# Four tiles' edges packed one behind the other in 17 chunks instead of 18 chunks in a graph kernel

## The edit

The edges of a group's four tiles lie one behind the other without a gap, in 17 chunks of 128. A tile may lie in a fixed span of chunks (0 to 4, 3 to 8, 7 to 12, 11 to 16), so there are 23 pairs of tile and chunk. The group is gathered by 17 indirect DMAs instead of 18; everything made for each pair is made 23 times instead of 20, and the turned matrices are copied in six batches instead of five. The start of a tile now includes the edges of the tiles before it, which three more small matmuls add up, and the flag tests that every tile lies in its span. The diff, cut to its core:

```diff
-FULL = 4
-CAP = FULL * P + P // 2
-CH = FULL + 1
-NE = UT * FULL + UT // 2
+NE = 17
+SPAN = [(0, 5), (3, 9), (7, 13), (11, 17)]
+PAIRS = [(k, e) for k in range(UT) for e in range(*SPAN[k])]
+NPAIR = len(PAIRS)
+WIDE = max(hi - lo for lo, hi in SPAN)
+BATCHES = -(-NPAIR // UT)
...
+TINY = 1.0e-30
...
-        mtmp, keyb = scratch[:, 0:CH * P], scratch[:, 0:GW]
+        scratch = take(max(GW, NE * SLOTS))
+        keyb = scratch[:, 0:GW]
+        mtmp = scratch.bitcast(BF16)[:, 0:WIDE * P]
...
-        def chunk(k, c):
-
-            return k * FULL + c if c < FULL else UT * FULL + k // 2
-
         def tiles_of_chunk(e):
-            return [(k, c) for k in range(UT) for c in range(CH) if chunk(k, c) == e]
+            return [k for k, c in PAIRS if c == e]
...
-                pe.matmul(ps[:, OWN_BANK, BASE_AT:BASE_AT + UT], below, deg4, start=True, stop=True).then_inc(base_mm, 1)
+                pe.matmul(ps[:, OWN_BANK, BASE_AT:BASE_AT + UT], below, deg4, start=True, stop=False)
+                for k in range(UT - 1):
+                    mm = pe.matmul(ps[:, OWN_BANK, BASE_AT:BASE_AT + UT], ones, degz[:, k:k + UT],
+                                   start=False, stop=(k == UT - 2))
+                mm.then_inc(base_mm, 1)
...
-                    for c in range(FULL):
-                        e = k * FULL + c
-                        for r in range(2):
-                            mm = pe.matmul(ps[:, ROWS_BANK, e * LW:(e + 1) * LW], mf[g % 2][:, k, c * P:(c + 1) * P], lstb[:, r, k, :],
-                                           start=(r == 0), stop=(r == 1))
-                    if k % 2 == 1:
-
-                        e = UT * FULL + k // 2
-                        for j in range(4):
-                            mm = pe.matmul(ps[:, ROWS_BANK, e * LW:(e + 1) * LW], mf[g % 2][:, k - 1 + j // 2, FULL * P:CH * P],
-                                           lstb[:, j % 2, k - 1 + j // 2, :], start=(j == 0), stop=(j == 3))
+                    for e in range(NE):
+                        tiles = tiles_of_chunk(e)
+                        if tiles[-1] != k:
+                            continue
+                        for i, t in enumerate(tiles):
+                            at = PAIRS.index((t, e)) * P
+                            for r in range(2):
+                                mm = pe.matmul(ps[:, ROWS_BANK, e * LW:(e + 1) * LW], mf[g % 2][:, at:at + P], lstb[:, r, t, :],
+                                               start=(r == 0 and i == 0), stop=(r == 1 and i == len(tiles) - 1))
...
-                for k in range(UT):
-                    for c in range(CH):
-                        mm = pe.matmul(ps[:, bank, k * SLOTS * 3:(k + 1) * SLOTS * 3], rows[:, k * CH + c, :],
-                                       qv[:, chunk(k, c), :, :].rearrange("p s r -> p (s r)"),
-                                       start=(c == 0), stop=(c == CH - 1))
+                for j, (k, e) in enumerate(PAIRS):
+                    mm = pe.matmul(ps[:, bank, k * SLOTS * 3:(k + 1) * SLOTS * 3], rows[:, j, :],
+                                   qv[:, e, :, :].rearrange("p s r -> p (s r)"),
+                                   start=(e == SPAN[k][0]), stop=(e == SPAN[k][1] - 1))
...
             def sums(rows, edges):
 
-                for k in range(UT):
-                    for c in range(CH):
-                        mm = pe.matmul(ps[:, 6, k * TC:(k + 1) * TC], rows[:, k * CH + c, :], edges(chunk(k, c)),
-                                       start=(c == 0), stop=(c == CH - 1))
-                    if k == UT // 2 - 1:
+                for j, (k, e) in enumerate(PAIRS):
+                    mm = pe.matmul(ps[:, 6, k * TC:(k + 1) * TC], rows[:, j, :], edges(e),
+                                   start=(e == SPAN[k][0]), stop=(e == SPAN[k][1] - 1))
+                    if (k, e) == (UT // 2 - 1, SPAN[UT // 2 - 1][1] - 1):
                         mm.then_inc(half_sum_mm, 1)
...
+                    for c in range(BATCHES):
+                        m = g * BATCHES + ((gats_before(l) - 1) * NGR * BATCHES + c)
                         if not (isinstance(m, int) and m < len(banks)):
                             pe.wait_ge(mb_copied, m + (1 - len(banks)))
-                        for k in range(UT):
-                            mm = pe.matmul(ps[:, banks[c % len(banks)], k * P:(k + 1) * P],
-                                           st[:, b, c * UT + k, :], identb, start=True, stop=True)
+                        for j in range(c * UT, min((c + 1) * UT, NPAIR)):
+                            mm = pe.matmul(ps[:, banks[c % len(banks)], (j - c * UT) * P:(j - c * UT + 1) * P],
+                                           st[:, b, j, :], identb, start=True, stop=True)
                         mm.then_inc(mt_turned, 1)
 
                 def turn_of(g, i, b):
@@ -775,9 +771,9 @@
                     if l < NL - 1 and has(g - 2):
                         turn(AFTER[l][0], g - 2, b, Sparse)
                     if gat and has(g):
-                        pe.wait_ge(mb_copied, g * CH + ((gats_before(l) - 1) * NGR + 1) * CH)
+                        pe.wait_ge(mb_copied, g * BATCHES + ((gats_before(l) - 1) * NGR + 1) * BATCHES)
                         pe.wait_ge(um_ready, gn)
-                        own_to_edges(lambda k, c: mb[:, (k * CH + c) * P:(k * CH + c + 1) * P])
+                        own_to_edges(lambda j: mb[:, j * P:(j + 1) * P])
                     if l == 1 and has(g - 3):
                         product(3, g - 3, 1 - b, Sparse)
                     if l < NL - 1 and has(g - 2):
@@ -910,14 +906,16 @@
                 banks = [0, 1]
 
                 def copy_rows(g):
-                    for c in range(CH):
-                        act.wait_ge(mt_turned, g * CH + ((gb - NGR) * CH + c + 1))
-                        act.activation(mb[:, c * UT * P:(c + 1) * UT * P], ps[:, banks[c % len(banks)], :],
+                    for c in range(BATCHES):
+                        act.wait_ge(mt_turned, g * BATCHES + ((gb - NGR) * BATCHES + c + 1))
+                        at, n = c * UT * P, min(UT, NPAIR - c * UT) * P
+                        act.activation(mb[:, at:at + n], ps[:, banks[c % len(banks)], 0:n],
...
-                    es = slice(half * UT * CH // 2, (half + 1) * UT * CH // 2)
+                    first = [k for k, _ in PAIRS].index(UT // 2)
+                    es = slice(first, NPAIR) if half else slice(0, first)
...
-                dve.tensor_scalar(dgb[:, n], dg[:, n], -1.0, BIG, ALU.add, ALU.mult)
+                llink(dve.tensor_scalar(dgb[:, n], dg[:, n], -1.0, BIG, ALU.add, ALU.mult))
+                dve.tensor_scalar(dg[:, n], dg[:, n], TINY, None, ALU.max)
...
-                dve.tensor_tensor(endall[:, n], base, deg4, ALU.add)
-                llink(dve.tensor_tensor(end4, base, deg4, ALU.add))
+                llink(dve.tensor_tensor(startall[:, n], base, offs, ALU.add))
+                llink(dve.tensor_tensor(endall[:, n], startall[:, n], deg4, ALU.add))
...
-                    llink(dve.tensor_scalar(mtmp, number[:, k % 2, :], lst[:, k, SLOTS:SLOTS + 1], None, ALU.is_ge))
-                    dve.scalar_tensor_tensor(out=mf[g % 2][:, k, :], in0=number[:, k % 2, :], scalar=end4[:, k:k + 1], in1=mtmp,
-                                             op0=ALU.is_lt, op1=ALU.mult).then_inc(mf_ready, 1)
+                    t, n = g * UT + k, (SPAN[k][1] - SPAN[k][0]) * P
+                    at = PAIRS.index((k, SPAN[k][0])) * P
+                    llink(dve.tensor_scalar(mtmp[:, 0:n], number[:, 0:n], startall[:, t:t + 1], None, ALU.is_ge))
+                    dve.scalar_tensor_tensor(out=mf[g % 2][:, at:at + n], in0=number[:, 0:n], scalar=endall[:, t:t + 1],
+                                             in1=mtmp[:, 0:n], op0=ALU.is_lt, op1=ALU.mult).then_inc(mf_ready, 1)
...
-                dve.tensor_scalar(rowi[:, n, 0:FULL], rows[:, 0:UT * FULL, SLOTS + 1].rearrange("p (k c) -> p k c", k=UT),
-                                  -1.0, None, ALU.add)
-                for a in range(2):
-                    dve.tensor_scalar(rowi[:, n, FULL].rearrange("p (j a) -> p j a", a=2)[:, :, a], rows[:, UT * FULL:NE, SLOTS + 1],
-                                      whose[:, a:a + 1], -1.0, ALU.mult, ALU.add)
+                for k, (lo, hi) in enumerate(SPAN):
+                    at = g * NPAIR + PAIRS.index((k, lo))
+                    dve.tensor_scalar(rowi[:, at:at + hi - lo], rows[:, lo:hi, SLOTS + 1], float(-1 - k * P), None, ALU.add)
...
+                blink(dve.scalar_tensor_tensor(out=bad, in0=startall, scalar=0.0, in1=bad, op0=ALU.is_lt, op1=ALU.add))
+                of_tile = lambda v, k: v.rearrange("p (g k) -> p g k", k=UT)[:, :, k]
+                for k, (lo, hi) in enumerate(SPAN):
+                    o = dve.scalar_tensor_tensor(out=of_tile(bad, k), in0=of_tile(endall, k), scalar=float((hi - lo) * P),
```

(110 more changed lines are left out.)

## What the kernel has to compute

```python
def gat(h, adj, W, a):                      # layers 0, 1, 3, 4
    Wh = h @ W
    e = leaky_relu(u(Wh)[:, None] + v(Wh)[None, :])
    att = softmax(where(adj > 0, e, -big), axis=1)
    return att @ Wh
def mean_layer(x, adj, weight, bias):       # layer 2
    x1 = (adj == 1) @ x / deg
    return concatenate([x1, x], axis=1) @ weight + bias
# L0: layers 0 and 1 with a mix and an MLP; L1: layer 2; L2: layer 3; L3: layer 4
x = layernorm(x + L0(x, adj)); x = layernorm(x + L1(x, adj))
x = layernorm(x + L2(x, adj)); x = layernorm(x + L3(x, adj))
```

## Baseline

| | before |
|---|---|
| median of 3 runs | 2542.05 us (2540.97 to 2543.6) |
| the profiled execution | 2532.45 us, span 2530.7 us |
| busy share of PE, DVE, ACT, POOL | 60%, 64%, 36%, 57% |
| gathers (line 495) | 1440, busy 1436.7 us |
| adjacency loads | 256 of 1 MB, until about 740 us |
| granted TensorE clock, mean | 0.61 of full speed |

### One profiled run, no edit

The page is one execution under the profiler, slowest core; times in us unless marked ns, Lnnn a source line. Parts: engine busy times, 40 slices in busy tenths (PEclk is TensorE's granted clock), DMA queues, the critical chain, the costliest instruction groups (busy, mean ns, idle before and its releaser), DMA issues.

```text
span 2530.7 us, 36926 instructions
## 1 busy us (share of the span) xinstructions
PE 1519.9 (60%) x10742; PEld 1224.6 (48%) x10742; DVE 1626.7 (64%) x6736; ACT 911.4 (36%) x1217; POOL 1454.8 (57%) x1482
## 2 busy tenths in 40 slices
PE   4557767676764356777725655544767663555554
PEld 3323434344444346667625555443666652545544
DVE  2468888888886357878733344434767763666766
ACT  4567777777750022332311111111222220222221
POOL 2024344352536277777437777737777763777773
PEclk9767888887885556655655555555555555555555
DMA  9999999999971112222112222211222221122221
GB/s 333 323 381 416 401 400 388 403 398 398 409 279 24 19 27 32 35 33 34 25 19 33 33 35 35 35 21 28 34 33 34 32 31 19 30 35 33 34 31 23
DMA packets 136051, 339.56 MB, mean 134 GB/s; under 512 B 77870, under 2 KB 79918, under 8 KB 103023
## 3 DMA queue, kind: packets, MB, share of 16 engines
q1 hardware_dynamic: 89774, 286.41, 30.0%
q0 software_dynamic: 46080, 50.96, 13.7%
HBM read 323.86 MB, written 13.40 MB: 133 GB/s over the span
## 4 chain that ended last, share of the span: by engine, by line
DMA 30%; POOL 22%; issue 18%; PE 15%; DVE 9%; ACT 3%; SPq 1%; DVEq 0%; POOLq 0%; ACTq 0%
DMA adjq<-adj 23%; POOL arena L495 22%; DMA arena<-table,arena 7%; PE ps L697 6%; PE ps L548 4%; DVE arena L1397 2%; PE ps L563 2%; ACT arena L915 1%; PE ps L761 1%; PE ps L678 1%; SPq L393 1%; ACT arena L904 1%; DMA table<-tab 1%; ACT xt L838 1%; ACT arena L925 0%
## 5 line engine op out<-in xcount | busy, mean ns | idle before, releaser
L495 POOL DMA_INDIRECT arena<-table,arena x1440 | 1436.7, 998 | 1042.8 <-issue 432.8
L697 PE MATMUL ps<-arena 128*128 128x66 f32 x3200 | 642.2, 396 | 263.0 <-DVE arena L1447 92.0
L697 PEld LDWEIGHTS ps<-arena 128*128 128x128 f32 x3200 | 630.1, 307 | 274.8 <-issue 225.8
L904 ACT ACTIVATE arena<-adjq 128x2048 bf16<-128x2048 int32 x256 | 489.0, 1910 | 212.8 <-DMA adjq<-adj 211.2
L925 ACT ACTIVATE arena<-arena 128x1280 f32<-128x1280 bf16 x128 | 161.7, 1264 | 611.0 <-PE ps L697 334.3
L646 PE MATMUL ps<-arena 128*128 128x512 bf16 (+2 forms) x1792 | 327.1, 355 | 0.0
L1370 DVE TENSOR_SCALAR arena<-arena 128x128 bf16<-128x128 bf16 x1280 | 316.7, 275 | 2.0 <-issue 2.0
L678 PE MATMUL ps<-arena 128*128 128x48 bf16 x1280 | 62.1, 215 | 423.2 <-DVE arena L1397 423.2
L1397 DVE TENSOR_TENSOR arena<-arena 128x864 bf16<-128x864 bf16 x64 | 67.8, 1059 | 311.4 <-DMA arena<-table,arena 308.2
L678 PEld LDWEIGHTS ps<-arena 128*128 128x128 bf16 x1280 | 54.2, 117 | 433.8 <-DVE arena L1397 349.3
L915 ACT ACTIVATE arena<-ps 128x512 bf16<-128x512 f32 x240 | 132.6, 594 | 333.0 <-PE ps L761 332.8
(11 more groups left out here) (161 smaller groups left out, 1831.8 us busy)
## 6 DMA issues: line engine op xcount, KB each, us to landing
adjq<-adj SPq DMA_DIRECT2D x256, 1024.0 KB, 8.8
arena<-table,arena POOLq DMA_INDIRECT x1440
table<-tab SPq DMA_DIRECT2D x80, 138.0 KB
arena<-x_turned SPq DMA_DIRECT2D x1, 2048.0 KB, 15.6
result<-nodes SPq DMA_DIRECT2D x16, 128.0 KB, 2.0
w<-weights SPq DMA_DIRECT2D x1, 346.8 KB
nodes<-x SPq DMA_DIRECT2D x1, 0.2 KB, 23.2
```

The source lines that it names most:

```text
L495: pool.indirect_dma_start(feat[:, b, e, :], None, tables[l % 2], bass.IndirectOffsetOnAxis(ap=idx[:, at:at + 1], axis=0)).then_inc(gathere ...
L697: mm = pe.matmul(ps[:, 6, k * TC:(k + 1) * TC], rows[:, k * CH + c, :], edges(chunk(k, c)), start=(c == 0), stop=(c == CH - 1))
L904: act.activation(ab[:, b, r * QC:(r + 1) * QC], adjq[:, r, :], ACT.Copy, accum_out=rs[:, bass.ds(t, 1), r]).then_inc(converted, 1)
```

## Measured

New time over old: 0.9667, so faster.

The kernel after takes 2456.77 us (median of 4 runs, 2454.14 to 2462.61) against 2542.32 us (2540.97 to 2543.6): a ratio of 0.9667 with a 95% interval of 0.9652 to 0.9683, or 85.5 us less. The profiled executions differ by less, 2530.7 against 2456.8 us of span, since the one of before was among the short ones; a second profile of it spans 2537.0 us.

The account below looks back on a forecast made before the run. GpSimd's stream of gathers was taken to set the pace in layers 1 to 4, the adjacency load before that. 2542 - 83 (gathers) - 3 (first stage) + 10 (drains) + 5 (stretched gathers) = 2471 us, range 2455 to 2495.

Parts of the forecast that it names:

- 86 us for the gather: One gather less per group: 83 us saved in layers 1 to 4, perhaps 3 us more in the first stage.
- The sum for layers 1 to 4: GpSimd's gathers in layers 1 to 4: one fewer in each of 64 groups, 64 x 1.296 = 83 us saved.
- The first stage's term: First stage: few gathers behind the last adjacency load save perhaps 3 us; before that, the load hides the change.
- The pairs' price: Three added pairs per group: 10 us at layer drains and the end, plus 5 us allowed for stretched gathers.
- 10 us for the drains: Where a layer drains before the next table is stored, and at the end: 2 us in each of five places.
- 5 us for longer gathers: GpSimd's gathers: a little more VectorE work could stretch them from their usual 0.94 us; 5 us allowed.
- Both still fit in the new 22 us: Layer 1: TensorE and VectorE, 17 us busy each per group, with up to 3 us more still fit 22 us.
- The strongest way to a slower kernel: Edges miss the fixed spans, layers go dense: five matrix passes, about 740 us each, over 4000 us; chance of slower 0.04.

## Afterwards

### Why the prediction was right, and where it was off

The forecast was 2471 us with a range of 2455 to 2495; measured were 2456.77 us. The direction and the mechanism held; the gain was 85.5 us instead of 71, and the time lies at the low edge of the range.

**The main cause: one gather less in each group.** In the later layers GpSimd issues one gather every 1.25 us or a little more and, within a layer, hardly waits for anything else, so a layer of 16 groups loses 16 gathers of time. With one spare gather for each group put back and all else left as in the kernel after, the kernel took 2535.3 us, 78.6 us more. With one gather for each group left out of the kernel before and its old packing of 20 pairs of tile and chunk kept (18th chunk's features as zeros), it took 2447.3 us, 92.2 us less than the kernel before's 2539.55 us in the same session. So the gather is worth 79 to 92 us, and the whole gain of 85.5 us is its. The forecast had 86 us for the gather and 15 us against it for the three added pairs; with the old packing the gather gave 92.2 us, and the new packing took 9.4 us back. These are two misses of about 6 us each; with 2.8 us by which the kernel before was faster in the second session they make up the 14.5 us between forecast and measured gain.

**The sum for layers 1 to 4 held.** It was 64 groups x 1.296 us = 83 us; the stretches of gathers in the two profiles shrank by 83.0 us. That the two agree so closely is luck: the single layers did not gain alike (16.9, 18.9, 27.6, 19.7 us). Layer 1 lost 7 us to waits that were not foreseen, layer 3 gained about as much because its gathers got shorter.

**The first stage's term was too small.** It was put at 3 us, for the gathers behind the last adjacency load; before that, the load was said to hide the change. With the old packing, leaving out one gather brought the start of layer 1 from 865.08 or 868.68 us (two profiles of the kernel before) to 856.53 us, 9 to 12 us; with the new packing, putting one back moved it from 862.83 to 873.46 us. Behind the load it is about 4 us, near the 3 forecast: from the issue of the last load to the start of layer 1 it takes 133.8 us in both profiles of the kernel before and 129.8 us with 17 gathers and the old packing. The rest lies in the load itself, which the prediction took to hide the change: its last transfer is issued at 731.3 and 734.9 us before and at 726.7 us with 17 gathers and the old packing, at 730.3 us in the kernel after and at 737.1 us with the spare gather. These are single profiles, and why the load ends earlier is not shown. With the new packing layer 1 starts 6.3 us later than with the old one at 17 gathers. The prediction had no term for that either; whether the pairs or the longer list making cost it is not shown. The net, 2 to 6 us, hides both.

**The pairs' price was too high.** It was put at 10 us for the drains and 5 us for longer gathers, 15 us. Between the kernel with 17 gathers and 20 pairs and the kernel after, with 17 gathers and 23 pairs, lie 9.4 us. Nor did the price fall where it was put. In the traces of these two kernels (one profile each) the new packing costs 6.3 us before layer 1, 7.6 us from the first gather of layer 1 to that of layer 2, 1.1 us in layer 2 and 1.3 us from the first gather of layer 4 to the end, and layer 3 is 5.8 us shorter. That the sum comes as near to the forecast as it does is partly luck. The drains, the times between the last gather of a layer and the first of the next, and the end gave back 12.8 us against the kernel before, 7.1 of them behind layer 1, but with 17 gathers and 20 pairs that drain is 67.2 us too, so there only 1.3 of the 7.1 us are the pairs'. The gathers did not get longer (mean 0.986 us, 0.992 before); in layer 3 they got shorter, and that alone is 5.8 us from its first gather to that of layer 4 (400.59 us with 23 pairs, 406.44 with 20). At 18 gathers the three pairs cost nothing that shows in the total: the kernel with the spare gather was 4.2 us faster than the kernel before.

**"Both still fit in the new 22 us" failed in layer 1.** I divided busy time by groups: 17 us each of VectorE and TensorE. But VectorE's turn, its work on one group from one use of gathered rows to the next, is a chain, not a sum: about 9 us pass from its first instruction on the gathered rows (1092.39 us) to TensorE's matmuls for the scores (1101.81 us), and at the jump of its loop it stood still for 3 us in every second group. The turn lasted about 23.6 us in the second half of layer 1 (998.7 to 1187.8 us for eight groups). With 18 gathers in a group, 23.3 us, that wait fell together with the wait for rows: VectorE waited for rows 12 times in layer 1, and only once, for 3.2 us, bare. With 17 it was bare four times. So GpSimd waited for the release of one of its two buffers three times (8 us), and the drain behind layer 1 grew from 61.4 to 68.5 us. With 17 gathers and 20 pairs the turn lasted 22.7 us (992.4 to 1174.3 us for eight groups), the same four waits were there, and none for a buffer: it takes the jump and the pairs together. From its first gather to that of layer 2, layer 1 gained 9.7 us where layer 2, from its first gather to that of layer 3, gained 17.8. With VectorE's loop of that layer written out the 3 us waits and the buffer waits were gone, the drain was 63.8 us and layer 1 took 5.2 us less (423.0 for 428.2). In the total it was 4.1 us, or about 1 us by the ratios to the kernel before in each session, and the timed runs of the two overlap: the trace shows the mechanism, and the totals do not show its price.

The Trainium skill, in "Runtime: NRT & Kernel Launch", section "Instruction fetch mechanics", says that prefetch of instructions is sequential and that a taken branch to a target outside the current window stalls until the target is fetched. The traces agree as far as they go: 2.8 to 3.1 us at the jump, none when the loop is written out. Whether the target lay outside the window no run here shows.

**The strongest way to a slower kernel did not come about:** it was that some group's edges would not fit the fixed spans and the flag would send all layers over the whole matrix. The lists fit, and the later layers ran on them.

**What stays open** is why the gathers of layer 3 are shorter with the new packing. It goes with the packing and not with the number of gathers: their mean there is 1.020 us (18 gathers) and 1.023 us (17) with the old one, 0.990 (18) and 0.997 us (17) with the new. The traces show where it lies. Measured against the usual 0.944 us, the gathers of layer 3 that began under the two long VectorE instructions on gathered rows (lines 1397 and 1447 before, 1401 and 1451 after) were 18.6 us longer together before and 18.5 us with 17 gathers and the old packing, but 10.9 us with 18 and 12.8 us with 17 in the new. These two instructions are 17 chunks wide in the new packing and 18 in the old; whether their length or the moment at which the gathers meet them makes the difference is not shown.

### What to carry to other kernels

When one engine issues a steady stream of small transfers without waiting, price a change by the number of transfers times their spacing, and let the other engines' busy time grow as long as their turn, not only their busy sum, is shorter than the stream's. A turn is read from the timeline, from one wait for data to the next, with the loop's jump in it; a stall that falls together with a wait costs nothing until the wait is taken away. And look at each drain between stages by itself: that is where hidden extra work comes out.

### What the runs showed of the hardware that I had not expected

I had allowed 5 us for gathers stretched by VectorE; which of its instructions do it, the traces show. In layer 3 of the kernel after, GpSimd and VectorE:

```profile
1691.11 0.94 POOL L491 DMA_INDIRECT arena<-table,arena  x1 [0.30 <-issue]
1692.29 1.01 DVE L1401 TENSOR_TENSOR arena<-arena 128x816 bf16<-128x816 bf16 x1 [20.56 <-DMA arena<-table,arena]
1692.36 1.75 POOL L491 DMA_INDIRECT arena<-table,arena  x1 [0.30 <-issue]
...
1694.41 0.94 POOL L491 DMA_INDIRECT arena<-table,arena  x1 [0.30 <-issue]
```

The gather that starts while line 1401, with two inputs from the on-chip memory SBUF, is running lasts 1.75 us, its neighbours 0.94. In that layer 11 gathers started under line 1401 and were 0.59 us longer than the usual 0.944 us on the mean, and 15 under line 1451, also with two inputs there, 0.42 us; 77 started under line 1374, which has one tensor input, and were 0.005 us longer. Layer 2 has neither line 1401 nor 1451, and its gathers take 0.954 us on the mean. Lines 1401 and 1451 are also the longest of these instructions, but length alone does not do it. VectorE has shorter ones of 0.42 us of both kinds; in layers 1 to 4 of the six traces, 319 gathers that started under those with two inputs from SBUF (lines 1318, 1319 and 1328 of the kernel after) were 0.06 to 0.11 us longer on the mean by line. The 229 that started under those with one (lines 1316 and 1320) were at most 0.001 us longer, and 29 under one whose second input lies in PSUM, where TensorE writes (line 1466), were not longer. The Trainium skill, in "SBUF — State Buffer", section "Who interferes with whom", says that a VectorE instruction with two inputs in that memory contends with a GpSimd instruction that reads it; the traces agree, with 0.59 us against 0.005, and the rows of the gathers name arena, which lies in SBUF, among their inputs.
